# Local attention by half tiles, and the first feed-forward channels ahead of the barrier

### What does this kernel compute?

```
h  = layernorm(x) * (1 + ca) + sa                      # ca, sa, ga, ... from silu(c) @ wmod
q  = rmsnorm(rope(h @ Wq_c @ Wq_up)) * q_w             # 16 heads of 128
k  = rmsnorm(rope(h @ Wk)) * k_w ;  v = h @ Wv         # one head of keys and values
ck = rmsnorm(16 tokens of h @ W_comp) * k_w            # 64 compressed keys a batch
c_out  = softmax([q @ ck^T * s where block ended, sink]) @ ck
sw_out = softmax([50 * tanh(q @ k^T * s / 50) where 0 <= i - j < 128, sink]) @ v
x  = x + ga * (per group (c_out + sw_out) @ Wg) @ Wo
x  = x + gb * ffn(layernorm(x) * (1 + cb) + sb)        # silu gate * up, 1408 wide, int weights
```

### Which lines change?

It has two parts.

**Half tiles.** A tile's queries are laid out as units of 64 tokens x 2 heads instead of 128 tokens x 1 head. For the 64 tokens of a half the window reaches over three blocks of 64 keys, of which the first and the last are complementary. So `scores` takes 64 compressed keys (always all) and 192 window keys: 256 columns for every tile. `merge` works on 64 columns of each unit instead of 128. `window_values` runs, for each half, three passes of 256 columns with the 128 values that the merged columns stand for, and then two of 256 columns with the masked part: the masked high probabilities lie on partitions 0 to 63 and the masked low ones on 64 to 127 of one operand, and the value differences are loaded in a matching order. In the groups that start a batch the first half's three are left out. The window's mask for a batch's start becomes two DVE instructions instead of one. Keys and values lie in DRAM so that a half's 192 (or 128) can be read at any multiple of 64; loads are more and smaller, x is loaded and stored in two halves, and the values are loaded apart from the keys.

**Ahead of the barrier.** The first chunk's transposes, channels, low parts and flag move into the drain steps, and the buffers that they fill are placed so that they don't overlap what is still in use.

```diff
-    rows = x[bass.ds(tile * P, P), :] if not isinstance(tile, int) else x[tile * P:(tile + 1) * P, :]
+    first = tile * P + half * R
+    rows = x[bass.ds(first, R), :] if not isinstance(tile, int) else x[first:first + R, :]
     return rows.rearrange("(n m) c -> m n c", m=M)
...
 def load_x(c):
-                sp.dma_start(xs[:, slot, t], token_rows(x_tok, c * CHUNK + t)).then_inc((x_even, x_odd)[slot], 16)
+                for half in range(2):
+                    sp.dma_start(xs[half_rows(half), slot, t], token_rows(x_tok, c * CHUNK + t, half)
+                                 ).then_inc((x_even, x_odd)[slot], 16)
...
-        PER = P // M
+        PER = R // M
+        halves = hT[:].rearrange("p a k t (h n) -> p a k (t h) n", h=2)
...
                 pe.matmul(bank[0][:, 0:2 * P].rearrange("p (a t n) -> p a t n", a=2, n=PER), comp_w[:, m % SPLITS, 0, k],
-                          hT[:, :, k, :, at], start=(m == 0 and k == 0), stop=False)
+                          halves[:, :, k, :, at], start=(m == 0 and k == 0), stop=False)
...
-KEYS = 2 * P + NB
+KEYS = NB + 3 * R
...
+            heads = T[:].rearrange("p (a h n) -> p h a n", a=2, n=R)
             for h in range(HG):
-                last = pe.transpose(T[:, h * P:(h + 1) * P], qn[:, g.slot, h], ident)
+                last = pe.transpose(heads[:, h], qn[:, g.slot, h], ident)
...
-            width = 2 * P + g.blocks
-            keys = (k_st[:, g.tile_slot, 0, 0:width], k_st[:, g.tile_slot, 1, 0:width])
-            for h in range(HG):
-                query_parts = [qT[:, g.slot, part, h * P:(h + 1) * P] for part in range(2)]
-                last = three(S[:, h, 0:width], [(query_parts, keys)])
+            for u in range(HG):
+                keys = k_st[:, g.tile_slot, u // 2]
+                query_parts = [qT[:, g.slot, part, u * P:(u + 1) * P] for part in range(2)]
+                last = three(S[:, u, 0:KEYS], [(query_parts, (keys[:, 0], keys[:, 1]))])
...
-            vs = v_st[:, g.tile_slot]
-            whole = ((vs[:, 0, 0], vs[:, 0, 1]), (pp[:, g.slot, WHOLE, 0], pp[:, g.slot, WHOLE, 1]))
-            masked = ((vs[:, 1, 0], vs[:, 1, 1]), (pp[:, g.slot, MASKED, 0], pp[:, g.slot, MASKED, 1]))
-            three(O[:], [masked] if g.starts_batch else [whole, masked], stop=False)
+            vs, ps = v_st[:, g.tile_slot], pp[:, g.slot]
+            for half in range(2):
+                cols = slice(half * WG // 2, (half + 1) * WG // 2)
+                if not (g.starts_batch and half == 0):
+                    three(O[:, cols], [((vs[:, 2 * half], vs[:, 2 * half + 1]), (ps[:, HIGH, cols], ps[:, LOW, cols]))],
+                          start=half == 0, stop=False)
+                for n in range(2):
+                    pe.matmul(O[:, cols], vs[:, 4 + 2 * half + n], ps[:, MASKED, cols],
+                              start=g.starts_batch and half == 0 and n == 0, stop=False)
...
-            up = kons[:, K_UP:K_UP + P].bitcast(U32).unsqueeze(1).broadcast_to([P, HG, P])
-            dve.copy_predicated(S_NOW, up, S_PREV).then_inc(s["merged"], 1)
+            take = kons[:, K_TAKE:K_TAKE + R].bitcast(U32).unsqueeze(1).broadcast_to([P, HG, R])
+            dve.copy_predicated(S_OLD, take, S_NEW).then_inc(s["merged"], 1)
...
 # masked_low (DVE), and masked_high (POOL) likewise with HIGH and rows 0:R
-            dve.tensor_tensor(pp[:, g.slot, MASKED, 1].rearrange("p (h n) -> p h n", h=HG),
-                              pp[:, g.slot, WHOLE, 1].bitcast(F32).rearrange("p (h n) -> p h n", h=HG),
-                              low.unsqueeze(1).broadcast_to([P, HG, P]), ALU.mult).then_inc(s["pm_lo"], 1)
+            dve.tensor_tensor(pp[R:P, g.slot, MASKED].rearrange("p (h n) -> p h n", n=R),
+                              pp[0:R, g.slot, LOW].bitcast(F32).rearrange("p (h n) -> p h n", n=R),
+                              low.unsqueeze(1).broadcast_to([R, WG // R, R]), ALU.mult).then_inc(s["pm_lo"], 1)
...
-              (4, project_second), (1, transpose_query), (3, window_values), (3, compressed_values), alone=EVERY)
-        # first_transposes' lines and the flag's matmul stood here
+              (4, project_second), (1, transpose_query), (3, window_values), (3, compressed_values), alone=EVERY,
+              after={2: first_transposes})
...
+        def first_channels():
+            wait(act, "sc_mm", GROUPS)
+            for k in range(KC):
+                act.wait_ge(norm["tr_mm"], k + 1)
+                if k:
+                    act.wait_ge(norm["h_lo"], k)
+                for out in (norm["hT"][0][:, 0, k], norm["hfull"][:]):
+                    act.activation(out, bank[k][:], ACT.Identity, scale=modT2[:, KC + k, 0:1],
+                                   bias=modT2[:, k, 0:1]).then_inc(norm["h_hi"], 1)
...
-              (1, query_high), (2, compressed_exp), (2, over_sum))
+              (1, query_high), (2, compressed_exp), (2, over_sum), after={3: first_channels})
...
+        def channel_low(k):
+            dve.wait_ge(norm["h_hi"], 2 * k + 2)
+            dve.tensor_tensor(norm["hT"][0][:, 1, k], norm["hfull"][:], norm["hT"][0][:, 0, k].bitcast(F32), ALU.subtract
+                              ).then_inc(norm["h_lo"], 1)
...
-              alone=EVERY, after={2: first_statistics, 3: first_normal, 4: first_weights})
+              alone=EVERY, after={0: first_flag, 1: first_statistics, 2: first_normal, 3: first_low, 4: last_low, 5: first_weights})
...
 # POOL
-              (2, over_sum_last), (0, rotate), (2, compressed_over_sum), after={2: first_deviation})
+              (2, over_sum_last), (0, rotate), (2, compressed_over_sum), after={1: first_deviation})
...
         for t in range(2):
-            load(t, t)
+            load_keys(t, t)
         units.load_rest(sp)
         sp.wait_ge(units.sd_done, 1)
+        for t in range(2):
+            load_values(t, t)
+        sp.wait_ge(units.f_lo, H)
         for t in range(2):
             load_x(t, t)
```

More of the change, by code:

```diff
@@ L806, in comp @@
                 pe.matmul(bank[0][:, 0:2 * P].rearrange("p (a t n) -> p a t n", a=2, n=PER), comp_w[:, m % SPLITS, 0, k],
[L807 to L808 removed]
+                          halves[:, :, k, :, at], start=(m == 0 and k == 0), stop=False)
+                last = pe.matmul(bank[0][:, 0:P], comp_w[:, m % SPLITS, 1, k], halves[:, 0, k, :, at], start=False,
                                  stop=(m == M - 1 and k == KC - 1))
@@ L1062, in scores @@
             wait(pe, "qT_lo", g.n())
-            wait(pe, f"k_in{g.tile_slot}", g.loaded(48))
+            wait(pe, f"k_in{g.tile_slot}", g.loaded(64))
             wait(pe, "tanhed", g.n(1))
@@ L1095, in window_values @@
         def window_values(g):
-            wait(pe, f"v_in{g.tile_slot}", g.loaded())
+            wait(pe, f"v_in{g.tile_slot}", g.loaded(80))
             wait(pe, "p_lo", g.n())
@@ L1243, in compressed_logits @@
             wait(dve, "c_sub", g.n(4))
-            at = K_CMASK + (g.tile() % TPB) * NB
-            mask = kons[:, at:at + g.blocks].unsqueeze(1).broadcast_to([P, HG, g.blocks])
+            first = SLIDE if g.starts_batch else NB - g.blocks
+            mask = kons[:, K_CMASK:K_PERSIST].rearrange("p (u n) -> p u n", u=HG)[:, :, first:first + g.blocks]
             dve.scalar_tensor_tensor(logits[:, g.j, :, 0:g.blocks], S_COMP[:, :, 0:g.blocks], LENGTH * SCALE, mask,
@@ L1424, in add_tile @@
                 wait(pool, "y_st", g.tiles())
-                wait(pool, f"x_in{slot}", g.loaded())
+                wait(pool, f"x_in{slot}", g.loaded(32))
                 pool.tensor_tensor(x_t[:, slot], x_t[:, slot], y_t[:], ALU.add).then_inc(s["x_done"], 1)
@@ new lines, in load_values @@
+        def load_values(t, slot):
+            free("cv_mm", GPT * (t - 1))
+            for half in range(2):
+                sp.dma_start(v_st[:, slot, 2 * half:2 * half + 2].bitcast(F32),
+                             v_parts[0][bass.ds((t + t // TPB) * P + half * R, P)]).then_inc(s[f"v_in{slot}"], 16)
+            both = v_parts[1][bass.ds(t * P, P)]
+            sp.dma_start(v_st[0:R, slot, 4:8].rearrange("p (h a) n -> p h (a n)", h=2).bitcast(F32),
+                         both.rearrange("(h r) a n -> r h (a n)", h=2)).then_inc(s[f"v_in{slot}"], 16)
+            for part in range(2):
+                sp.dma_start(v_st[R:P, slot, 4 + part:8:2].bitcast(F32),
+                             both[:, 1 - part].rearrange("(h r) n -> r h n", h=2)).then_inc(s[f"v_in{slot}"], 16)
@@ L1459, in load @@
             sp.dma_start(ck_st[:, slot].bitcast(F32),
                          ck_parts[bass.ds(t // TPB, 1)].rearrange("t p a n -> (t p) a n")).then_inc(s[f"c_in{slot}"], 16)
+        def load(t, slot):
+            load_keys(t, slot)
+            load_values(t, slot)
         def store(t, slot, nth):
             sp.wait_ge(s["x_done"], t + 1)
-            sp.dma_start(token_rows(x_mid, t), x_t[:, slot]).then_inc(s[f"x_out{slot}"], 16)
-            sp.wait_ge(s[f"x_out{slot}"], 16 * nth + 16)
```

(16 more changed lines are left out.)

258 lines of the change are left out of this document (144 added, 114 removed).

### What does the profiler show before the change?

How to read it: one execution, slowest core, us unless ns; L and a number is a source line. 1 busy time by engine, 2 the same in 40 slices (tenths; PEclk the granted TensorE clock), 3 DMA queues, 4 the chain that set the end, 5 groups by cost and what they waited for, 6 DMA issues and landing times. The chain is left out here.

```text
span 997.5 us, 16004 instructions
## 1 busy us (share of the span) xinstructions
PE 925.0 (93%) x4766; PEld 775.7 (78%) x4766; DVE 667.1 (67%) x1248; ACT 576.8 (58%) x1565; POOL 562.5 (56%) x759
## 2 busy tenths in 40 slices
PE   4988898799999999999999999999859899999996
PEld 4987776578888888887788888888638688888885
DVE  4464568688888888888988888888736433232312
ACT  0445445577777777777777777777345523324221
POOL 0165001588888888888888888887404222222222
PEclk9999899899999999999999999999969999999998
DMA  8656667013123131230241312321080020020101
GB/s 271 189 202 229 246 212 256 6 33 130 27 56 138 44 114 48 59 129 27 55 139 43 114 48 59 130 78 65 12 336 1 1 72 14 1 85 1 43 0 44
DMA packets 52738, 93.66 MB, mean 94 GB/s; under 512 B 9920, under 2 KB 29376, under 8 KB 49728
## 3 DMA queue, kind: packets, MB, share of 16 engines
q1 hardware_dynamic: 42192, 65.30, 20.6%
q10 hardware_dynamic: 10480, 27.47, 7.7%
HBM read 75.33 MB, written 26.08 MB: 102 GB/s over the span
## 5 line engine op out<-in xcount | busy, mean ns | idle before, releaser
L1032 PE MATMUL banks<-fold,aoT 128*128 128x512 f32 x768 | 192.6, 399 | 1.4 <-DVE aoT L1238 1.4
L1635 PE MATMUL banks<-hT,w_hi 128*128 128x512 f32 x704 | 173.5, 399 | 12.0 <-ACT hfull L1660 10.0
L1783 POOL TENSOR_TENSOR gus<-arena,gus 128x512 fp32r<-128x512 f32 x43 | 64.8, 1507 | 189.2 <-ACT gus L1683 189.2
L1635 PEld LDWEIGHTS banks<-hT,w_hi 128*128 128x128 f32 x704 | 133.0, 192 | 42.6 <-ACT hfull L1660 11.4
L1032 PEld LDWEIGHTS banks<-fold,aoT 128*128 128x128 f32 x768 | 139.4, 188 | 29.2 <-DVE aoT L1238 1.8
L1032 PE MATMUL banks<-k_st,qT 128*128 128x320 f32 (+6 forms) x768 | 121.2, 307 | 0.0
L1749 DVE SCALAR_TENSOR_TENSOR arena<-banks,sg,arena 128x512 f32<-128x512 f32 x44 | 33.1, 751 | 131.3 <-ACT arena L1678 131.3
L1032 PEld LDWEIGHTS banks<-k_st,qT 128*128 128x128 f32 x768 | 107.1, 188 | 0.5 <-DVE qT L1283 0.5
L1678 ACT ACTIVATE arena<-banks,sg 128x512 f32<-128x512 f32 x44 | 30.2, 687 | 123.5 <-PE banks L1635 123.5
L1032 PE MATMUL banks<-pp,v_st 128*128 128x512 f32 x360 | 99.2, 409 | 0.0
L1599 PE MATMUL banks<-w_hi,gus 128*128 128x512 f32 x352 | 87.3, 390 | 1.4 <-DVE gus L1754 1.1
(11 more groups left out here) (189 smaller groups left out, 1960.6 us busy)
## 6 DMA issues: line engine op xcount, KB each, us to landing
arena<-in_wq_blocks ACTq DMA_DIRECT2D x8, 1056.0 KB, 4.9
wq_words<-in_wq_blocks ACTq DMA_DIRECT2D x8, 1056.0 KB, 7.0
w_lo<-wq_words SPq DMA_DIRECT2D x11, 768.0 KB, 9.8
go_raw<-in_w_go SPq DMA_DIRECT2D x16, 512.0 KB, 6.1
arena<-in_L_attn_h SPq DMA_DIRECT2D x16, 256.0 KB, 5.5
comp_raw<-in_w_comp SPq DMA_DIRECT2D x16, 256.0 KB, 5.4
v_parts<-v_out ACTq DMA_DIRECT2D x4, 1024.0 KB, 4.5
k_st<-k_parts SPq DMA_DIRECT2D x32, 128.0 KB, 2.6
```

Of the source, the lines that this page charges most:

```text
L1032: last = pe.matmul(out, lhs[a], rhs[b], start=start and q == 0 and u == 0, stop=stop and q == n - 1 and u == 2)
L1635: last = pe.matmul(GU[2 * (n % 2) + w][:], parts[a][:, PLACE[h], cols], hT[:, c % 2, x, k], start=(k == 0 and q == 0), stop=(k == KC - 1 a ...
L1783: pool.tensor_tensor(gus[:, n % 2, 1], gu[:, n % 2], gus[:, n % 2, 0].bitcast(F32), ALU.subtract).then_inc(gu_lo, 1)
```

### What were the times without the change?

| what | value |
|---|---|
| runs before | 999.84, 1000.38, 998.05 us; median 999.84 |
| profiled execution | 999.27 us, of which the span from the first to the last instruction is 997.5 us |
| PE busy | 925.0 us (93%), 4766 matmuls |
| DVE, ACT, POOL busy | 667.1 (67%), 576.8 (58%), 562.5 us (56%) |
| mean granted PE clock | 0.979 |

### What did the forecast say?

PE was taken to bound the attention, except where a chain PE -> ACT -> DVE -> PE through bank T sets the time. 999.3 - 12.2 (attention) + 0.8 (opening) - 3.1 (end) = 984.8, predicted 985 us, range 975 to 996.

### Faster or slower?

The kernel now needs 1.3% less time.

The changed kernel took 987.99 us (median of 4, 986.75 to 990.28), the kernel before 1000.11 beside it. The ratio is 0.9871, with a 95% interval of 0.9836 to 0.9906: 12 us faster, where 985 was forecast.

What follows compares the result with a forecast made beforehand.

Steps and rivals of the forecast that it cites:

- Scores: Attention scores on PE: 14.5 us of columns removed, only 0.9 us gained, since the chain through bank T sets the time.
- Values: Attention values: ten matmuls of 256 columns replace six of 512, 1.27 us a block, 0.19 saved in 42 groups, 8.0 us.
- Rival A: Scores and values of every group: weight load, not columns, sets a matmul's spacing; slower, 1019 us; chance 0.05.
- Steps behind POOL's addition: 14 attention groups bound by POOL: the smaller merge gives 0.15 us a group, 2.1 us in all.
- Batch starts: Eight groups starting a batch: merge gives 0.3 us, mask in two instructions takes about 0.15 back; 1.2 us gained.
- Opening: Ahead of the attention: +1.0 for x loads, +0.5 for compressed keys' matmuls, -0.7 for Wg loads; +0.8 us.
- The runs of 4 elements: Opening: compressed keys' matmuls read runs of 4 elements instead of 8; between 0 and +3 us, taken as 0.5.
- the earlier Wg loads: Ahead of the attention: values and compressed keys load later, about 1.9 us of issuing; 0.7 us of PE's waits gained.
- End: Drain, barrier and feed-forward start: first down matmuls at 743.4 against 746.57, 3.1 us gained (0 to 6).
- DVE's last reading slipped: Drain: statistics and small operations ahead of step 2 delay DVE's last reading from T by 2.0 us (0 to 2.9).
- The casts: Before the barrier: DVE casts two weight blocks for 2.89 us behind the channels, from 727.8 to 730.7.
- The 32 matmuls: Feed-forward start: all channels' matmuls at once, 32 x 0.243 + 2.5 for the lower clock, 10.3 us.

Runs made afterwards that it cites:

- e2: Kernel after without the third pass of the local scores, 8 matmuls of 256 columns a group instead of 12: 986.12 us, ratio 0.9834.
- e5: Kernel after with POOL's division of the compressed probabilities (`pc`) ahead of the rotation's last two operations: 985.32 us, ratio 0.9849.
- e4: Kernel after with the mask of a batch's first tile in one DVE instruction instead of two: 985.53 us, ratio 0.9827.
- e1: Kernel after with only the half tiles; first chunk's channels, lows and flag put back as in the kernel before: 990.16 us, ratio 0.9872.
- e10: Kernel after with compressed transposes in bank O, one mask instruction, DVE's casts between the channels' low parts, fourth head's division on ACT: 976.94 us, ratio 0.9755.
- e6: Kernel after with compressed transposes in bank O and POOL's `pc` division ahead of the rotation's last two operations: 984.25 us, ratio 0.9835.

### Why was the prediction right, and where its terms were off?

**Scores: right.** 0.9 us was forecast for 14.5 us of work taken out. e2 takes out 32 us more and gains nothing. The busy table alone would have promised all of it.

**Values: right in size.** 1.27 us for the block, the number taken. 40 steady steps went from 325.1 to 318.0 us, 0.18 each against 0.19 and the small part of the scores. This trace has ten at 0.127 us, and six at 0.243 before. The Trainium skill ("TensorE: Matmul & The Clock Gate", section "Back-to-back issue gap") gives 81 ns at 128 columns and 131 ns at 512, by which ten of 256 would take an estimated 0.98 us and six of 512 only 0.79; the measurement decides against it here. Rival A is out.

**Steps behind POOL's addition: wrong in form, 2.1 forecast.** The 13 steps gained 2.4 us together, but six of them gained 0.33 each (8.40 to 8.07 on average) and the seven long ones 0.06 each (61.1 to 60.7 us in all). There PE waits for POOL, and e5 shows that the place of `pc` in POOL's order sets them; that the merge's saving on DVE doesn't reach POOL follows from the 0.06. Why the other six gained twice the forecast was not tested.

**Batch starts: the term that was mis-sized.** -1.2 was forecast; the seven intervals measured grew by 1.3 us. The step that failed is "the mask in two instructions takes about 0.15 back". By itself the second instruction costs 0.07 us, less than that. What the sum hadn't was POOL beside it: its subtraction holds up the second half of the mask, so 1.18 us stood for 0.69, and its masking holds up `masked_low`, which took 1.17 to 1.19 us instead of 0.70 in most of these steps. e4 gives the first part back: 8.44 us, 0.12 under the 8.56 of before. The last three intervals gained 0.8, and the attention came to -9.0, not -12.2.

**Opening: right as far as it can be told.** The profiled execution showed +5.2, six times the forecast. It doesn't repeat. Eleven profiles with this opening (after, e1 to e10) reach the transposes of `ck_raw` between 122.6 and 131.7 us, mean 126.8; before did at 126.5. The runs of 4 elements cost nothing: in e1 a matmul took 384 ns, against the 385 of the earlier trace rows.

```profile
L825 PE MATMUL banks<-hT,comp_w 128*128 128x256 f32 x64 | 19.2, 384 | 3.1 <-DVE comp_w L623 3.1
```

In the kernel after it was 406 ns, at a mean granted clock of 0.89 in that stretch, against 0.94 in e1 and 0.93 in before. The clock falls at other places too: the 48 matmuls of the earlier trace rows took 7.49 us instead of 5.99 in the kernel after, in a stretch with 0.79 against 1.00 before, and 7.47 to 7.50 in seven more of the eleven.

```profile
48.00:56.00 8.00, 8.00 (x57) 8.00 (x57) 2.68 (x4) 3.26 (x8) 2.11 (x2) 0.79 0.62 203
```

From `ck_raw` to the first query the eleven took 39.9 to 40.96 us, mean 40.2, against 40.61: 0.4 gained, of the 0.7 put on the earlier Wg loads. Seven took 39.9, and there the last Wg load had landed 3.3 to 4.0 us before the query. In before and in the four others (40.4 to 40.96) it landed 3.2 us before it, so there that load still was the last. What makes the clock fall in some executions and not in others was not settled.

**End: right, by errors that offset each other.** Six profiles with this drain (after, e2 to e6) give 32.75 to 35.47, mean 34.3 us, against 37.55: 3.2 gained, 3.1 forecast. DVE's last reading slipped as said: the compressed transposes wait 3.19 us. The casts were last on DVE before the barrier, but took 1.82 us; the 2.89 of the earlier trace rows had been taken with POOL's addition of the tile beside them. From the casts' end, 725.41, SP passed the barrier 1.7 us later, near the 1.9 as costed, but PE's first matmul stands another 1.2 behind that, which wasn't in the sum. The 32 matmuls took 8.93 us, not 10.3 (8.93 to 10.39 in the six). The granted clock was at its upper level about 3 us after they began, where the forecast had taken over the 5.5 of the last 26 before:

```profile
730.00:732.00 2.00, 2.00 (x7) 1.58 (x7) 0.00 (x0) 0.00 (x0) 0.00 (x0) 0.67 1.00 384
732.00:734.00 2.00, 2.00 (x10) 1.63 (x10) 0.00 (x0) 0.37 (x1) 0.00 (x0) 1.00 1.01 409
```

What the slip costs besides wasn't in the forecast. Where PE stood idle for 1.5 us at this place (before, e1) it now stands for 2.3 to 3.2. In nine of the ten profiles with this drain the granted clock falls behind that, and the twelve matmuls of the project take 4.11 to 5.47 us instead of 3.00. The kernel after is the one exception, with the same wait of 3.19 us as e4:

```profile
705.03 4.58 PE L1054 MATMUL banks<-fold,aoT 128*128 128x512 f32 x12
```

The windows of e4 from 704 to 710 us have 0.83, 0.50 and 0.81; that is 1.6 of the 1.85 us by which its drain is longer. So the 4.8 us that the profile of the kernel after shows are a lucky draw, and 3.2 is the usual gain; that it hits the forecast's 3.1 is luck too, since this loss, the 1.2 on PE and the two terms costed too high (the casts and the 32 matmuls) offset each other.

Sum of the terms by the repeated stretches: -9.0 in the attention, about -3.2 at the end, 0 in the opening, 12.2 us. The medians differ by 12.1. The forecast had 14.5. The attention is 3.2 short of it: 2.5 at the batch starts and 1.0 in the steady and last steps, while the steps behind the addition gave 0.3 more than forecast. The opening's 0.8 was not lost, and the end gave 0.1 more, which leaves 2.3.

### What carries over to other kernels?

Before counting removed columns, compare two tiles of different width: a stretch that doesn't grow with its work is a chain of other engines, however busy the row reads. When such a chain is cut, the next one is close behind (here POOL at 0.3 us, then DVE and POOL in each other's way), so look for it in the same step before sizing the gain. And when an instruction of a full engine is split, look at what another engine starts between the halves: the second DVE instruction alone cost 0.07 us, and with POOL's subtraction beside it 0.49, which ate the gain of the batch starts.

### What was not expected of the hardware?

DVE's masking, with both operands in SBUF, and POOL's exclude each other: DVE's took 0.69 us alone and up to 1.83 beside POOL's. The window's mask at a batch's start, with both operands in SBUF too, and POOL's subtraction do the same (e4). That DVE's reading from PSUM isn't held in the same way is seen in the step of e6, where DVE's logits and merge, both reading PSUM, keep their 0.42 us beside POOL's work:

```profile
413.20 0.42 DVE L1284 SCALAR_TENSOR_TENSOR logits<-banks,kons 128x256 f32<-128x256 f32 x1
413.54 0.42 DVE L1291 COPY_PREDICATED banks<-kons,banks 128x256 f32<-128x256 uint32 x1
```

The other surprise is the spread of identical work ahead of the attention, 9 us between executions, which is of the size of the whole gain: one profile of this kernel can't tell what an edit does to the opening.
